# First three score slots computed tile by tile, and the first pair's side tasks two slots later

**Profiler page.** One profiled execution on the slowest core, in us unless ns is written; L12 is line 12 of the kernel. 1 busy time (PEld: TensorE's weight loads), 2 busy tenths in 40 slices (PEclk: granted clock), 3 DMA queues, 4 the chain that ended last, 5 costly groups with the idle time before them and its releaser, 6 DMA issues.

```text
span 308.6 us, 6819 instructions; the slowest of 8 cores (304.6 to 308.6 us)
## 1 busy us (share of the span) xinstructions
PE 286.1 (93%) x2511; PEld 259.3 (84%) x2511; DVE 258.3 (84%) x593; ACT 218.1 (71%) x444; POOL 192.3 (62%) x236
## 2 busy tenths in 40 slices
PE   7799688998999999999998999999999999899990
PEld 3688558698998988998997889899899988699990
DVE  3556997789999999999899999989999863578885
ACT  2446765947897887787878778697787877937440
POOL 7364005978566787766677766667475544257895
PEclk9759776579999999999999999999999999999997
DMA  6823000000000000000000000000000000000003
GB/s 166 254 69 69 2 0 2 0 3 0 2 0 2 0 4 2 0 2 0 2 0 3 0 3 0 3 2 0 3 0 2 1 2 0 2 3 0 2 6 60
DMA packets 6517, 5.19 MB, mean 17 GB/s; under 512 B 4589, under 2 KB 5973, under 8 KB 6485
## 3 DMA queue, kind: packets, MB, share of 16 engines
q1 hardware_dynamic: 5753, 4.19, 5.2%
q10 hardware_dynamic: 732, 0.58, 0.9%
HBM read 3.24 MB, written 0.51 MB: 12 GB/s over the span
## 4 chain that ended last, share of the span: by engine, by line
PE 58%; DVE 21%; issue 8%; POOL 7%; DMA 3%; ACT 2%; ACTq 0%; DVEq 0%; POOLq 0%
PE ps L1066 27%; PE ps L988 7%; PE ps L1081 6%; POOL Fl L1564 5%; DVE fx L1763 4%; DVE Fh L1772 4%; PE ps L1096 4%; DMA xt<-in_x 3%; DVE nmax L1859 2%; PE ps L1019 2%; PE ps L1013 2%; PE ps L985 1%; PE ps L1014 1%; PE ps L1044 1%; PE ps L1184 1%
## 5 line engine op out<-in xcount | busy, mean ns | idle before, releaser
L1564 POOL TENSOR_TENSOR Fl<-fx,Fh 128x496 fp32r<-128x496 f32 x81 | 103.3, 1281 | 62.1 <-DVE Fh L1772 59.0
L1066 PE MATMUL ps<-fkh,Fh 128*124 128x248 f32 x384 | 72.5, 298 | 0.6 <-ACT Fh L1421 0.3
L1763 DVE SCALAR_TENSOR_TENSOR fx<-fg,mix,ps 128x496 f32<-128x496 f32 x96 | 68.8, 720 | 2.0 <-ACT ps L1281 1.9
L1066 PE MATMUL ps<-fkh,Fl 128*124 128x248 f32 x384 | 66.7, 282 | 3.0 <-POOL Fl L1564 3.0
L1281 ACT ACTIVATE ps<-fq,mix 128x496 f32<-128x496 f32 x96 | 65.2, 682 | 1.3 <-DVE fx L1763 1.1
L1066 PE MATMUL ps<-fkl,Fh 128*124 128x248 f32 x384 | 65.8, 281 | 0.0
L1345 ACT ACTIVATE prob<-ps,nmax 124x248 f32<-124x248 f32 x128 | 52.7, 465 | 14.5 <-DVE nmax L1859 14.3
L1066 PEld LDWEIGHTS ps<-fkh,Fh 128*124 128x124 f32 x384 | 54.9, 190 | 3.6 <-issue 1.4
L1066 PEld LDWEIGHTS ps<-fkh,Fl 128*124 128x124 f32 x384 | 53.9, 188 | 4.5 <-POOL Fl L1564 4.5
L1772 DVE CAST Fh<-fx 128x496 fp32r<-128x496 f32 x90 | 55.2, 613 | 0.0
L1066 PEld LDWEIGHTS ps<-fkl,Fh 128*124 128x124 f32 x384 | 54.2, 189 | 0.0
(11 more groups left out here) (261 smaller groups left out, 497.1 us busy)
## 6 DMA issues: line engine op xcount, KB each, us to landing
xt<-in_x SPq DMA_DIRECT2D x3, 224.0 KB, 6.0
late<-in_late SPq DMA_DIRECT2D x1, 644.0 KB, 10.0
oT<-in_wall SPq DMA_DIRECT2D x1, 520.0 KB, 10.7
zs<-zh SPq DMA_DIRECT2D x8, 62.0 KB, 2.1
zs<-zl SPq DMA_DIRECT2D x8, 62.0 KB, 2.1
out_dram<-h_all SPq DMA_DIRECT2D x4, 112.0 KB
wf<-in_wf SPq DMA_DIRECT2D x1, 416.0 KB, 8.6
weights<-in_weights SPq DMA_DIRECT2D x1, 256.0 KB, 6.7
```

What stands on the lines that cost most here:

```text
L1066: mm = pe.matmul(dst, F_[:, u % 2, o, ft, b * N + t * NT:b * N + (t + 1) * NT], k_[:, par, ft, b * N:(b + 1) * N], start=n == 0, stop=n == ...
L1564: gp.tensor_tensor(Fl[:, u % 2, o, ft, :], fx[:, k % 4], Fh[:, u % 2, o, ft, :].bitcast(F32), ALU.subtract).then_inc(lo_ready[True], 1)
L1763: nv.scalar_tensor_tensor(out=fx[:, k % 4], in0=fg[:, (par + shift) % 2, ft, :], scalar=mix[:, 1, ft, head:head + 1], in1=part(n), op0=ALU ...
```

**Timings so far.**

| quantity | before |
|---|---|
| median of 3 runs | 307.98 us (307.93 to 309.79) |
| span of the profiled execution, slowest core | 308.6 us |
| span of the 8 cores | 304.6 to 308.6 us |
| TensorE busy | 286.1 us (93%) |
| VectorE busy | 258.3 us (84%) |
| ScalarE busy | 218.1 us (71%) |
| GpSimd busy | 192.3 us (62%) |
| share of TensorE in the chain that ended last | 58% |
| share of VectorE in it | 21% |

**Computes.**

```python
qkv = (x @ w_qkv.T + b_qkv).reshape(b, n, 3, h, hd).transpose(2, 0, 3, 1, 4)
q, k, v = (qkv[0], qkv[1], qkv[2])
qgr, _ = jnp.linalg.qr(q)
kgr, _ = jnp.linalg.qr(k)
attn_grass = jnp.einsum('bhnd,bhmd->bhnm', qgr, kgr) ** 2 * grassman_scale
dots = jnp.einsum('bhnd,bhmd->bhnm', q, k)
a = jnp.concatenate([dots * scale, dots ** 2 * riem_scale, attn_grass], axis=1)
...
a = jnp.einsum('oc,bcnm->bonm', conv_w, a) + conv_b[None, :, None, None]
a = jax.nn.softmax(a, axis=-1)
out = jnp.einsum('bhnm,bhmd->bhnd', a, v)
```

**Change tried.** The scores of slots 0, 1 and 2 are no longer made slot by slot. A new function `opening` makes them together, in the order of the tiles: the high products of the first head's three tiles, those of the second head's, and last the low products of all six tiles, each tile for all three slots. The three slots' scores are reported ready only with their last low product. The feature tasks of the first pair start at slot 2 in place of slot 0, and the key's splitting follows one slot later. Tile 2's low part is made by VectorE again, in the prologue, and not by GpSimd.

```diff
--- before.py
+++ after.py
@@ -726,6 +726,8 @@
         FEATURES, FINISH = 10, 4
 
         LAST_FINISH = 5
+
+        FIRST_DELAY = 2
         NS, UNITS = 16, H // UH
         TILES = UH * FT
         ALL_TILES = TILES * UNITS * NP
@@ -751,10 +753,15 @@
 
             return LAST_FINISH if last else FEATURES
 
+        def first_feature(p):
+
+            return FIRST_DELAY if p == 0 else 0
+
         def slot_task(p, par, s, first, last, feature, finish):
 
-            if s < FEATURES and not last:
-                feature(task_base(p) + s, s, p + 1, 1 - par)
+            k = s - first_feature(p)
+            if 0 <= k < FEATURES and not last:
+                feature(task_base(p) + k, k, p + 1, 1 - par)
             k = s - first_finish(last)
             if not first and 0 <= k < FINISH:
                 finish(task_base(p) + k + (0 if last else FEATURES), k, p - 1, 1 - par)
@@ -786,16 +793,13 @@
 
         ON_POOL = (0, 1, 3, 4, 5)
 
-        POOL_ALONE = 2
-
         def is_on_pool(p, k):
-            return k % TILES in ON_POOL or (p, k) == (0, POOL_ALONE)
+            return k % TILES in ON_POOL
 
         def lows(p, k, on_pool):
 
             share = len(ON_POOL) if on_pool else TILES - len(ON_POOL)
-            moved = int((p, k) >= (0, POOL_ALONE)) * (1 if on_pool else -1)
-            return moved + share * (UNITS * p + k // TILES) + sum((j in ON_POOL) == on_pool for j in range(k % TILES + 1))
+            return share * (UNITS * p + k // TILES) + sum((j in ON_POOL) == on_pool for j in range(k % TILES + 1))
 
         def pairs(prologue, slot, epilogue):
 
@@ -1102,25 +1106,25 @@
                     def slot(p, par, s, first, last):
                         S = NS * p + s
                         u = s // 4
+                        if S < SCORE_BANKS:
+                            if S == SCORE_BANKS - 1:
+                                opening()
+                                slot_task(p, par, s, first, last, feature, finish)
+                                turn(0, 0)
+                            return
                         if s == 0:
 
                             pe.wait_ge(kl_ready, FT * (p + 1))
                         if s % 4 == 0:
 
                             pe.wait_ge(hi_ready, TILES * (UNITS * p + u) + FT)
-                        if S >= SCORE_BANKS:
-
-                            pe.wait_ge(exp_done, S - SCORE_BANKS + 1)
-                        if S == SCORE_BANKS - 1:
-                            pe.wait_ge(mcl_ready, 1)
+                        pe.wait_ge(exp_done, S - SCORE_BANKS + 1)
                         scores(p, s, par, 0)
                         turns_otok = not first and s == first_finish(last) + 2
                         if not turns_otok:
                             slot_task(p, par, s, first, last, feature, finish)
                         if s % 4 == 0:
                             pe.wait_ge(hi_ready, TILES * (UNITS * p + u) + TILES)
-                        if S == 0:
-                            pe.matmul(ps[:, O_BANK, 0:PW], w1l[C:, 0, 0:128], zs[C:, 0], start=True, stop=True)
                         if last and s == NS - 1:
                             turn_z2(0)
                         scores(p, s, par, 1).then_inc(l_ready, 1)
@@ -1132,8 +1136,45 @@
                         if s == 10:
                             for b in range(2):
                                 values(2 * p, S - 3, 0, b, par)
-                        if not (first and s < 2):
-                            turn(S - 2, s % 2)
+                        turn(S - 2, s % 2)
+
+                    def opening():
+
+                        def term(S, o, ft, F_, k_, start=False, stop=False):
+                            b, t = S // 2, S % 2
+                            return pe.matmul(ps[0:NT, score_bank(S), o * N:(o + 1) * N],
+                                             F_[:, 0, o, ft, b * N + t * NT:b * N + (t + 1) * NT],
+                                             k_[:, 0, ft, b * N:(b + 1) * N], start=start, stop=stop)
+
+                        def highs(S, o, ft):
+                            term(S, o, ft, Fh, fkh, start=o == 0 and ft == 0)
+                            term(S, o, ft, Fh, fkl)
+
+                        pe.wait_ge(kl_ready, FT)
+                        for ft in range(FT):
+
+                            pe.wait_ge(hi_ready, ft + 1)
+                            for S in range(2):
+                                highs(S, 0, ft)
+
+                        pe.wait_ge(mixed_ready, FT + 2)
+                        for ft in range(FT):
+                            highs(2, 0, ft)
+
+                        pe.wait_ge(mcl_ready, 1)
+                        pe.matmul(ps[:, O_BANK, 0:PW], w1l[C:, 0, 0:128], zs[C:, 0], start=True, stop=True)
+                        for ft in range(FT):
+
+                            pe.wait_ge(hi_ready, FT + ft + 1)
+                            for S in range(SCORE_BANKS):
+                                highs(S, 1, ft)
+                        for k in range(TILES):
+
+                            pe.wait_ge(lo_ready[is_on_pool(0, k)], lows(0, k, is_on_pool(0, k)))
+                            for S in range(SCORE_BANKS):
+                                mm = term(S, k // FT, k % FT, Fl, fkh, stop=k == TILES - 1)
+                                if k == TILES - 1:
+                                    mm.then_inc(l_ready, 1)
 
                     def keep_busy(n, bank):
 
@@ -1305,6 +1346,7 @@
                     def second_tile(p, par, s):
 
                         q, par = p + 1, 1 - par
+                        s -= first_feature(p)
                         if s == T_Q1 + 1:
                             nc.scalar.activation(fq[0:C, par, 2, :], qa[0:C], ACT.Square)
                         if s == T_Q1 + 2:
@@ -1592,7 +1634,7 @@
                             if k == T_Q3:
                                 pool.wait_ge(mb_ready, q)
                             else:
-                                pool.wait_ge(lo_ready[True], lows(q - 1, tile_stepped(T_K3) - 1, True))
+                                pool.wait_ge(lo_ready[True], lows(q - 1, tile_stepped(T_K3 + first_feature(q - 1)) - 1, True))
                                 pool.wait_ge(kl_ready, FT * q + 1)
                             pool.wait_ge(side_free, count + 1)
                             fill_unit(2 * q + (1 if k == T_Q3 else 2), fq[:, par, 1, :] if k == T_Q3 else kx[:, 2, :])
@@ -1602,12 +1644,13 @@
                     def slot(p, par, s, first, last):
                         S = NS * p + s
                         steps(p, s, lambda p, k: low(p, k - 1, par))
-                        if s < 3 and not last:
-                            expand(p + 1, s)
+                        third = s - first_feature(p)
+                        if 0 <= third < 3 and not last:
+                            expand(p + 1, third)
                         slot_task(p, par, s, first, last, feature, lambda *_: None)
-                        if s == FEATURES + 2 and not last:
+                        if s == FEATURES + 2 + first and not last:
                             low_k(p + 1, 1 - par, 0, 2, 2)
-                        if s == FEATURES + 3 and not last:
+                        if s == FEATURES + 3 + first and not last:
                             low_k(p + 1, 1 - par, 2, 1, 3)
                         if not first and s == first_finish(last) + FINISH - 1:
                             center(p - 1)
@@ -1865,24 +1908,18 @@
                         step(p, tile_at(s, two[0]), par)
                         slot_task(p, par, s, first, last, feature, finish)
                         if len(two) == 2:
-                            if S:
-                                step(p, tile_at(s, two[1]), par)
-                            else:
-                                mixed(p, tile_at(s, two[1]), par)
-                                row_max(S)
-                                high(p, tile_at(s, two[1]) - 1, par)
-                        if s == FEATURES + 1 and not last:
+                            step(p, tile_at(s, two[1]), par)
+                        if s == FEATURES + 1 + first and not last:
                             dve.wait_ge(tile2_ready[T_K1], p + 2)
                             split_k(p + 1, 1 - par, 0, 2)
-                        if s == FEATURES + 2 and not last:
+                        if s == FEATURES + 2 + first and not last:
                             dve.wait_ge(unit_row, 2 * (p + 1) + 2)
                             split_k(p + 1, 1 - par, 2, 1)
                         if not first and s == first_finish(last) + FINISH + 1:
                             variance(p - 1)
                         if last and s == NS - 1:
                             split_z2(0)
-                        if S:
-                            row_max(S)
+                        row_max(S)
                         if last and s == 12:
```

(1 more changed line is left out.)

**Predicted.** TensorE was taken to wait for tiles at half clock at the loop's start, then to set the pace, VectorE close to its limit; 2.0 us won less 1.3 us of side products gives 0.7 us won: 307.3 us, range 305.7 to 308.8.

**After the run.** New time over old: 1.0115, so slower.

The changed kernel takes 312.16 us (median of 4 runs, 311.59 to 314.82) against 307.97 us before (307.93 to 309.79). The ratio is 1.0115 with a 95% interval of 1.0061 to 1.0169: slower by about 3.5 us by the ratio, which the experiments are compared by too, and by 4.2 us by the medians. The spans of the eight cores are 307.3 to 310.7 us; before they were 304.6 to 308.6 us. The changed kernel was timed only here. Beside the experiments the kernel before took 310.01 and 309.39 us, so a ratio is compared with one from another set of runs only to some tenths of a per cent.

A forecast was written before the change was run, and what follows sets the result against it.

The forecast's parts named there:

- VectorE's late start: Behind the opening: VectorE's first maximum starts at 65.4 instead of 62.61 us, and unit 1's steps queue behind it.
- the side products: After slot 4: TensorE owes two more, 0.46 us for the first G product and about 0.85 for V, 1.3 us.
- Provided that VectorE ... does not take it back at the pair's end.: First pair's end: the 0.7 us gain holds unless VectorE, idle 2.8 us more before the opening's end, takes it back.
- The strongest way to the other side: Opening: clock rises no earlier than 66, slot 4's lows at 75.9; 0.7 us lost, 308.7 us; no separate chance given.
- The opening's clock and its end: 54 products back to back from 55.84 us: clock up near 62.5, opening ends near 65.5.
- the clock term: Opening: clock some 3 to 4 us earlier, so 29 products at 0.23 us and 25 at 0.12.
- the sum: First pair: 2.0 us won at slot 4 against 1.3 us of side products, 0.7 us won.
- The last low tile of unit 1, 2.0 us earlier: Slot 4: GpSimd ends its last low near 74.5 instead of 76.47 us, 2.0 us won.
- 0.7 us won: Net gain forecast for the first pair, provided that VectorE does not take it back at the pair's end.

**Why the prediction was wrong.**

The main cause of the 1.15% (3.5 us) is one ready instruction that stood behind two waiting ones in GpSimd's queue, and that held TensorE for 2.9 us. The change moves the splitting of the next pair's keys one slot later, and with it the last low key tile from GpSimd's slot 13 to slot 14, behind two `Fl` tiles that wait for VectorE. Slot 16, the first of the second pair, needs that tile. TensorE stood still for 2.9 us, and on four of eight cores the clock then fell to 1.2 GHz, which cost those about 1.3 us more. With the splits put back alone the kernel took 1.0028 of the time before. With the one GpSimd call moved to the head of its slot it took 1.0037. The delay without the opening took 1.0148, and the opening without the delay 1.0003.

The queue's order is not the whole loss. Counted on each core from its first `Fl` tile on GpSimd, the changed kernel ends 3.5 us later than before. With the one call moved 1.3 us of that stay, with the splits put back 1.8 us, and with the opening alone 0.7 us. In each kernel with the opening slot 15, the first pair's last, is done 0.8 to 1.1 us later than before. How that rest divides between VectorE's late start, the side products and the clock was not isolated.

Point by point:

- *"Provided that VectorE ... does not take it back at the pair's end."* This is the step that failed. I looked for the risk at the second pair's start only in VectorE's total work, and took the delay of the tasks to be a plain shift by two slots. I did not follow the last link of the moved chain: product, split, low part, first use. Before, GpSimd's last low key tile was done at 106.08, and TensorE used it at 108.87: 2.8 us to spare. The slot that it moved to begins with two tiles that end at 109.29. It ended at 110.66. (The times before and after are of different cores.) It could have been foreseen: GpSimd's slot makes its `Fl` tiles first, and in the trace of before the two tiles of that slot, the first of them behind a wait of 1.09 us for VectorE, end at 110.05 (108.80 + 1.25). A key tile of about 1.3 us behind them would be done near 111.4, an estimate from those rows, 2.5 us after slot 16's start at 108.87.
- *The strongest way to the other side, 0.7 us lost by a clock that rises late.* The wrong rival: the clock rose early, and the kernel lost 3.5 us all the same.
- *The opening's clock and its end.* Right in direction and too small. I expected the rise 6 to 7 us behind the first product and the end after 9.7 us (55.84 to 65.5). On the traced core the clock rose between 56 and 58 us, at most 4.5 us behind the first product at 53.54, and the last product was done 8.7 us after it (53.54 to 62.24).
- *What that is worth.* Too high, since the clock term was read from the one core that was slowest before, and that core was the exception. There the clock stayed at 0.50 until 66 us; on four of the other cores it stood at 1.00 in 60 to 62, and in 62 to 64 on all seven. The opening without the delay measured no gain, 1.0003. The same core misled on the other side of the sum too, as the next point shows.
- *The last low tile of unit 1, 2.0 us earlier.* It ended 19.5 us after GpSimd's first `Fl`, where it had been 22.6 us (76.47 - 53.92), 3.1 us earlier, on two different cores. (The sum had it near 74.5, from a last high tile near 72.8; its own terms put that tile at 72.3.) But TensorE then stood 1.29 us for VectorE's `fq` at 75.04, a wait that the sum did not have. It was no new wait: seven cores stood 0.5 to 1.5 us at the like product before, and only the core that the sum was read from did not. VectorE's subtraction (`qs`) ahead of that `fq` took 2.81 us in its new place, where it had taken 1.42 us on the traced core before and 1.57 to 1.60 us on the others.
- *"0.7 us won" at the pair's end.* Counted from each core's own start of the loop, slot 15 was done 0.8 us later than before, so the sum had the wrong sign even ahead of the 2.9 us wait. The side products owed can't be all of it: with the opening alone, where none are owed, slot 15 was 0.8 us late as well. There the clock fell behind the opening on seven of eight cores, which the sum did not have either.

The clock's fall is told by the rows of the slowest core: 0.00 us of work in 108 to 110 us, a clock of 1.00 in 110 to 112, and 0.53 in 112 to 114. The Trainium skill ("TensorE: Matmul & The Clock Gate", section "HAM oscillation — how this bites in real kernels") describes the same: gaps in which TensorE idles bring its clock back to the half rate. The trace agrees, on four of eight cores here.

**What to carry to other kernels.**

When a chain of tasks is moved by some slots, follow each of its instructions to its new place in its engine's queue, and ask what stands ahead of it there and waits for what. The distance from an operand's end to its first use (2.8 us here) is the room there is; a queue position that depends on another engine can cost more than that though the operand and the engine are both ready. Urgent work with a ready input belongs at the head of a slot, ahead of work that waits. And a stage should be read on several cores before its clock is priced: the slowest core may be an exception.

**What the runs showed of the hardware that was not expected.**

A wait of the same 2.9 us brought the clock down on four cores of eight in the changed kernel and on all eight where the delay stood alone, so the same gap costs nothing or about 1.3 us. The clock fell behind shorter waits too: with the opening alone TensorE stood 2.15 us and, behind 2.2 us of work, 1.55 us for VectorE on core 0, and the clock was 0.59 in 70 to 72 us. It fell on seven of the eight cores; the eighth, with waits of 2.17 and 1.54 us, kept its clock.

VectorE's subtraction with both inputs in SBUF took this while GpSimd worked without a break beside it (timeline of the changed kernel, VectorE and then GpSimd):

```profile
69.73 2.81 DVE L1855 TENSOR_TENSOR qs<-qa,qs 64x496 fp32r<-64x496 f32 x1
```

```profile
70.37 1.26 POOL L1606 TENSOR_TENSOR Fl<-fx,Fh 128x496 fp32r<-128x496 f32 x1
71.60 0.41 POOL L850 TENSOR_TENSOR mbh<-mch,masks 128x128 fp32r<-128x128 f32 x1
71.97 0.85 POOL L850 TENSOR_TENSOR mbl<-mcl,masks 64x128 fp32r<-64x128 f32 x1
```

It was 2.80 or 2.81 us on all eight cores. The same instruction took 1.42 us on the slowest core before, 0.67 us on core 0 with the opening alone, where GpSimd stood idle from 64.49 us on and the subtraction began at 64.54, and 0.70 us in the second pair of the changed kernel, where GpSimd was at work too. The Trainium skill ("SBUF — State Buffer", section "SBUF: two separate sides") states that a VectorE instruction with two SBUF inputs and a GpSimd instruction that reads SBUF share one pair of ports, held by one at a time. The 2.81 us agree with that, but no run isolated it.
